# Graph attention, layer 1: two chunks per turn of the loop, TensorE links further ahead, PSUM shared out anew

### What is the reference?

```
xl = x @ W
e = leaky_relu((xl @ att_src)[src] + (xl @ att_dst)[dst], 0.2)
m = segment_max(e, dst)
e = exp(e - m[dst])
out = segment_sum(e / (segment_sum(e, dst)[dst] + 1e-16) * xl[src], dst) + bias
```

### What does the change do?

Each engine's turn in layer 1 handles a pair of chunks (p is a pair, i the chunk in it). Leaky ReLU, the search for the largest, the reduction of the turned maxima, exp of the weights and the sum over slots each take both chunks in one instruction; masks, running maxima, subtraction, rescaling and addition stay per chunk. `ps_lg` holds four pairs in four banks instead of four chunks, `pw` holds one pair, the sums of a pair share one bank, and the fade factors move from PSUM to SBUF. The maxima's turn is set four pairs ahead, their spread two. The windows `adw` go from 8 buffers to 4. Core of the diff:

```diff
         def _(pool):
...
-            def body(c, u, peeled):
-                pool.wait_ge(summed, c + 1 + LEAD)
-                gather(c + V, u, peeled and c + V == NC - 1)
-            over_chunks(pool, body, NC - V, V)
+            def body(p, v, peeled):
+                pool.wait_ge(summed, p + 1)
+                for i in range(2):
+                    gather(p * 2 + V + i, 2 * v + i, peeled and p * 2 + V + i == NC - 1)
+            over_chunks(pool, body, (NC - V) // 2, V // 2)
...
+            def sum_up(p, v):
+                pe.wait_ge(slots_summed, p + 1)
+                for i in range(2):
+                    for k in range(K):
+                        nc.tensor.matmul(ps_sum[:, i, 0:W], xg[:, 2 * v + i, k, 0:D], pw[:, i, k], start=(k == 0), stop=(k == K - 1))
+                    mm = nc.tensor.matmul(ps_sum[:, i, W:2 * W], ones, pws[:, i], start=True, stop=True)
+                mm.then_inc(summed, 1)
+
+            def body(b, v, peeled):
+                there = lambda ahead: not (isinstance(b, int) and not 0 <= b + ahead < NC // 2)
+                if there(2):
+                    spread_max(b + 2, (v + 2) % (V // 2))
+                if there(4):
+                    turn_top(b + 4, (v + 4) % (V // 2))
+                if there(1):
+                    sum_up(b + 1, (v + 1) % (V // 2))
+            for b in range(-4, 0):
+                body(b, b, True)
...
+            def weigh(p, v, j):
+                for i in range(2):
+                    base = known_base(nc, act, bases[j + i])
+                    act.wait_ge(shifted, p * 2 + i + 1)
+                    nc.scalar.copy(third[:, bass.ds(base, W)], newm[:, i]).then_inc(max_written, 1)
+                    nc.scalar.activation(fade[:, v % 2, i], fade[:, v % 2, i], ACT.Exp)
+                if not (isinstance(p, int) and p == 0):
+                    act.wait_ge(summed, p)
+                nc.scalar.activation(pw.rearrange("p i k w -> p (i k w)"), ps_lg[:, v % 4], ACT.Exp).then_inc(weighed, 1)
...
+            def body(b, v, peeled):
...
+                if there(5):
+                    logits(b + 5, (v + 5) % (V // 2))
+                if there(1):
+                    weigh(b + 1, (v + 1) % (V // 2), 2 * v + 2)
...
+            for b in range(-5, 0):
+                body(b, b, True)
...
+            def body(b, v, peeled):
...
+                if there(2):
+                    max_column(b + 2, ahead(2))
+                if there(4):
+                    leak(b + 4, ahead(4))
+                    find_off(b + 4, 0)
+                    mask(b + 4, ahead(4), 0)
+                    find_off(b + 4, 1)
+                if there(1):
+                    running = new_max(b + 1, ahead(1), 0, 2 * v + 2)
+                if there(4):
+                    mask(b + 4, ahead(4), 1)
+                if there(1):
+                    shift(b + 1, ahead(1), 0, running)
+                if there(0):
+                    window = rescale(b, v, 0, 2 * v)
+                    add_up(b, 0, window)
+                if there(1):
+                    running = new_max(b + 1, ahead(1), 1, 2 * v + 2)
+                if there(4):
+                    find_top(b + 4, ahead(4))
+                if there(1):
+                    shift(b + 1, ahead(1), 1, running)
+                if there(0):
+                    window = rescale(b, v, 1, 2 * v)
+                    add_up(b, 1, window)
+                if there(1):
+                    sum_slots(b + 1, ahead(1))
...
+            for b in range(-4, 0):
+                body(b, b, True)
+            over_chunks(dve, body, NC // 2, V // 2)
```

More of the change, by code:

```diff
@@ L993, in edges1 @@
         src_in = [sem(f"src1_in{i}") for i in range(2)]
-        ad_in = [sem(f"ad_in{u}") for u in range(U)]
+        ad_in = [sem(f"ad_in{u}") for u in range(4)]
         xl_in = m["rows_in"]
@@ L997, in edges1 @@
         summed_logit, leaky, off_ready, masked = sem("summed_logit"), sem("leaky"), sem("off_ready"), sem("masked")
-        largest, turned, column = sem("largest"), sem("max_turned_and_spread"), sem("max_column")
-        max_step, shifted = sem("max_step"), sem("shifted")
+        largest, turned, column = sem("largest"), sem("max_turned"), sem("max_column")
+        spread, max_step, shifted = sem("max_spread"), sem("max_step"), sem("shifted")
         weighed, summed, rescaled, added, set_up = sem("weighed1"), sem("summed1"), sem("rescaled"), sem("added1"), sem("set_up")
@@ L1007, in edges1 @@
         idx = sb("idx1", [P, 2, B * K], I32)
-        adw = sb("adw", [P, U, W])
+        adw = sb("adw", [P, 4, W])
         xg = sb("xg", [P, V, K, ROW1])
@@ L1011, in edges1 @@
         raw, off, pw = m["raw"], m["off"], m["pw"]
-        top = sb("top", [P, 2, W])
-        col = sb("col", [W, 2])
+        top = sb("top", [P, 2, 2, W])
+        col = sb("col", [W, 2, 2])
         newm = sb("newm", [P, 2, W])
-        drop = sb("drop", [P, 2, W])
+        fade = sb("fade", [P, 2, 2, W])
         pws = sb("pws", [P, 2, W])
         ps_lg = ps("ps_lg", [P, 4, G])
-        lg, fade = ps_lg[:, :, 0:K * W].rearrange("p b (k w) -> p b k w", w=W), ps_lg[:, :, K * W:(K + 1) * W]
+        lg = ps_lg.rearrange("p b (i k w) -> p b i k w", i=2, w=W)
         ps_tops = ps("ps_tops", [P, 2, G])
-        ps_top, ps_max = ps_tops[:, :, 0:P], ps_tops[:, :, P:P + W]
-        ps_sum = ps("ps_sum1", [P, 2, CE // 2])
+        ps_turned = ps_tops[0:W, :, 0:2 * P].rearrange("p b (i e) -> p b i e", i=2)
+        ps_max = ps_tops[:, :, 2 * P:2 * P + 2 * W].rearrange("p b (i w) -> p b i w", i=2)
+        ps_sum = ps("ps_sum1", [P, CE])[:, 0:4 * W].rearrange("p (i w) -> p i w", i=2)
         ps_iota = ps("ps_iota1", [P, G])[:, 0:W]
@@ L1035, in _, with load_window @@
             bases = base_registers(sp, regs, U, "sp1_base")
-            def load_window(u):
-                base = known_base(nc, sp, bases[u])
-                sp.dma_start(adw[:, u], m["ad_row"][bass.ds(base, W)].partition_broadcast(P)).then_inc(ad_in[u], 16)
+            def load_window(u, j):
+                base = known_base(nc, sp, bases[j])
+                sp.dma_start(adw[:, u % 4], m["ad_row"][bass.ds(base, W)].partition_broadcast(P)).then_inc(ad_in[u % 4], 16)
             load_src(0, 0)
             load_src(B * K, 1)
-            load_bases(sp, m, bases, 0)
+            load_bases(sp, m, bases[0:4], 0)
             sp.wait_ge(ad_copied, 1)
@@ L1048, in _ @@
             sp.wait_ge(ad_stored, 16)
-            for u in range(U):
-                load_window(u)
+            for u in range(4):
+                load_window(u, u)
             for g in range(1, NG):
@@ L1053, in _ @@
                 sp.dma_start(m["x1t_table"][:, at(g, G)], x1t[:, g]).then_inc(x1_stored[g // 5], 16)
-            def body(c, u, peeled):
[L1056 to L1060, removed]
+            def body(p, v, peeled):
+                c, u = p * 2, 2 * v
+                if u % U == 0 and not (peeled and c + 4 >= NC):
+                    load_bases(sp, m, bases[0:min(U, NC - 4 - c)] if peeled else bases, c + 4)
+                sp.wait_ge(summed_logit, p + 1)
+                if not (peeled and c + 4 >= NC):
+                    for i in range(2):
+                        load_window(u + i, u % U + i)
                 if u % B == 0 and not (peeled and c + 2 * B >= NC):
@@ L1063, in body @@
                     load_src((c - u) * K + (u // B + 2) * (B * K), u // B)
-            over_chunks(sp, body, NC, V)
+            over_chunks(sp, body, NC // 2, V // 2)
             for finished in m["used"]:
@@ L1080, in _, with body @@
                 gather(u, u)
-            def body(c, u, peeled):
-                pool.wait_ge(summed, c + 1 + LEAD)
-                gather(c + V, u, peeled and c + V == NC - 1)
-            over_chunks(pool, body, NC - V, V)
+            def body(p, v, peeled):
+                pool.wait_ge(summed, p + 1)
+                for i in range(2):
+                    gather(p * 2 + V + i, 2 * v + i, peeled and p * 2 + V + i == NC - 1)
+            over_chunks(pool, body, (NC - V) // 2, V // 2)
         @block.tensor
         def _(pe):
-            lead(pe, [summed], LEAD)
             nc.tensor.matmul(ps_tops[0:NB, 0, 0:P], both[:, :, 1], m["ident"][:], start=True, stop=True).then_inc(ad_turned, 1)
@@ L1124, in _ @@
             pe.wait_ge(row_kept, NG)
[L1125 to L1156, removed]
+            def turn_top(p, v):
+                pe.wait_ge(largest, p + 1)
+                for i in range(2):
+                    mm = nc.tensor.matmul(ps_turned[:, v % 2, i], top[:, v % 2, i], m["ident"][:], start=True, stop=True)
+                mm.then_inc(turned, 1)
@@ new lines, in spread_max @@
+            def spread_max(p, v):
+                pe.wait_ge(column, p + 1)
+                for i in range(2):
+                    mm = nc.tensor.matmul(ps_max[:, 1 - v % 2, i], col[:, v % 2, i:i + 1].to_broadcast([W, P]),
+                                          m["ident"][0:W, 0:W], start=True, stop=True)
```

(148 more changed lines are left out.)

### Where does the old version spend its time?

One profiled execution on the slowest core, in us unless ns is written; L12 is line 12 of the kernel. 1 busy time (PEld: TensorE's weight loads), 2 busy tenths in 40 slices (PEclk: granted clock), 3 DMA queues, 4 the chain that ended last, 5 costly groups with the idle time before them and its releaser, 6 DMA issues. The chain is left out here.

```text
span 4743.7 us, 77636 instructions
## 1 busy us (share of the span) xinstructions
PE 3855.8 (81%) x19682; PEld 3228.7 (68%) x19683; DVE 3151.6 (66%) x8278; ACT 1093.0 (23%) x4035; POOL 3393.5 (72%) x3437
## 2 busy tenths in 40 slices
PE   6898898888899898898888977777777777777778
PEld 5777777777787787777877755555555555555555
DVE  1787777676776777777546766666666666666657
ACT  3110000000010000000134433333333333333324
POOL 3577777777777777777457777777777777777752
PEclk9688778777777777878787555555555555555559
DMA  8566665665666666656323222222222222222224
GB/s 282 163 190 183 179 185 174 180 182 173 179 185 178 183 186 180 183 178 185 118 85 97 60 60 60 60 60 60 60 60 60 60 61 58 61 60 60 61 55 156
DMA packets 374944, 592.70 MB, mean 125 GB/s; under 512 B 150978, under 2 KB 203432, under 8 KB 373400
## 3 DMA queue, kind: packets, MB, share of 16 engines
q0 software_dynamic: 132880, 330.18, 25.8%
q1 hardware_dynamic: 241000, 254.83, 17.6%
q10 hardware_dynamic: 1008, 7.02, 0.4%
HBM read 551.16 MB, written 40.54 MB: 125 GB/s over the span
## 5 line engine op out<-in xcount | busy, mean ns | idle before, releaser
L393 POOL DMA_INDIRECT kv_g<-kv_table,idx x1661 | 1678.6, 1011 | 576.3 <-issue 493.0
L1075 POOL DMA_INDIRECT xg<-xl_table,idx x1661 | 1606.6, 967 | 518.6 <-issue 496.1
L1140 PEld LDWEIGHTS ps_sum<-pw,xg 128*128 128x128 f32 x3328 | 741.1, 328 | 165.0 <-DVE pws L1281 165.0
L1140 PE MATMUL ps_sum<-pw,xg 128*128 128x64 f32 x3328 | 819.3, 428 | 3.8 <-DVE pws L1281 2.2
L452 PE MATMUL ps_sum<-kv_g,hot 128*64 128x136 f32 x3328 | 613.5, 342 | 241.8 <-issue 240.0
L1127 PE MATMUL ps_tops<-ident,top 128*64 128x128 f32 x832 | 286.1, 448 | 542.8 <-DVE top L1253 542.6
L452 PEld LDWEIGHTS ps_sum<-kv_g,hot 128*64 128x64 f32 x3328 | 486.7, 169 | 310.1 <-issue 304.9
L438 PE MATMUL ps_pair<-w,eat 128*128 128x128 f32 x3328 | 619.4, 343 | 5.3 <-issue 5.3
L438 PEld LDWEIGHTS ps_pair<-w,eat 128*128 128x128 f32 x3328 | 526.8, 241 | 110.5 <-issue 70.8
L442 PE MATMUL ps_pair<-qw,hott 64*128 64x128 f32 x3328 | 588.0, 328 | 2.7 <-DMA qw<-q_table 2.7
L1239 DVE SCALAR_TENSOR_TENSOR ps_lg<-raw 128x256 f32<-128x256 f32 x416 | 183.2, 440 | 599.7 <-ACT raw L1188 592.8
(11 more groups left out here) (162 smaller groups left out, 4772.3 us busy)
## 6 DMA issues: line engine op xcount, KB each, us to landing
eat<-in_edges SPq DMA_DIRECT2D x416, 256.0 KB
local<-local_table SPq DMA_DIRECT2D x416, 128.0 KB
kv_g<-kv_table,idx POOLq DMA_INDIRECT x1661
xg<-xl_table,idx POOLq DMA_INDIRECT x1661, 2.5
qw<-q_table SPq DMA_DIRECT2D x416, 32.0 KB
adw<-ad_row SPq DMA_DIRECT2D x416, 32.0 KB, 3.6
kv_table<-kv_out SPq DMA_DIRECT2D x25, 512.0 KB, 2.6
xl_table<-xl SPq DMA_DIRECT2D x25, 264.0 KB, 2.6
```

Of the source, the lines that this page charges most:

```text
L393: nc.gpsimd.indirect_dma_start(out=kv[:, u, k, 0:2 * D], out_offset=None, in_=m["kv_table"], in_offset=bass.IndirectOffsetOnAxis(ap=idx[:, ...
L1075: nc.gpsimd.indirect_dma_start(out=xg[:, u, k], out_offset=None, in_=m["xl_table"], in_offset=bass.IndirectOffsetOnAxis(ap=idx[:, u // B, ...
L1140: nc.tensor.matmul(ps_sum[:, b, 0:W], xg[:, u, k, 0:D], pw[:, b, k], start=(k == 0), stop=(k == K - 1))
```

### How long did it take before?

| | |
|---|---|
| time, median of 3 (lowest, highest) | 4742.76 us (4730.82, 4758.85) |
| the profiled execution: time, span | 4745.49 us, 4743.7 us |
| busy share of the span: PE, VectorE, ScalarE, GpSimd | 81%, 66%, 23%, 72% |
| gathers of layer 1 | 1661, busy 1606.6 us, mean 967 ns |
| granted TensorE clock in the loop of layer 1 | 0.50 |
| layer 1's loop of chunks | about 2544 to 4611 us |

### Did it help?

Change in run time: +2.2%.

The changed kernel takes 4849.42 us (median, 4831.19 to 4862.6) against 4741.19 us: a ratio of 1.0218, 95% interval 1.0196 to 1.024. It is 108 us slower.

| stretch | before | after | difference |
|---|---|---|---|
| start of the first gather that waits for a sum | 2558.15 | 2564.84 | +6.7 |
| from there to the end of the last gather | 2032.3 | 2106.4 | +74.1 |
| from there to the end of layer 1's last addition | 21.0 | 45.9 | +24.9 |
| from there to the end of the kernel | 132.2 | 132.2 | 0 |

What follows compares the result with a forecast made beforehand. The prediction took layer 1's loop to be bound by GpSimd, which issues the gathers. Loop 0, start +10 and end +18 summed to +28 us, 4770 us, range 4750 to 4787.

Steps and rivals of the forecast that it cites:

- the ends of the stage: Start and end of layer 1's stage: the first sum comes later, more stays unsummed after the last gather; +10 and +18 us.
- The loop, +0 us: Layer 1's steady part: GpSimd's gather issue stays unchanged, wider VectorE operations only shorten work already waiting for data; about 0.
- The way named for a faster kernel: Layer 1's loop: less VectorE traffic or fewer waits bring all 1300 gathers to 0.94 us, saving 38 us; 4732 us.
- The start, +10 us: Layer 1's start: eight chunks instead of four pass the front half before the first sum, which covers two chunks; +10 us.
- The end, +18 us: After layer 1's last gather: five pairs remain unsummed at about 7.2 us each, roughly 40 us instead of 22; +18 us.
- Buffers handed back a pair at a time: Layer 1's loop: a pair has some 28 us to be summed and needs about 15, so gathers should not stall.

### Why was the prediction wrong?

Forecast were 4770 us (4750 to 4787), slower by 28 us; measured 4849.42 us, slower by 108. The direction was right, but it was forecast from the ends of the stage alone, which make up some 32 us of the 108. The term for the loop was wrong and carries the miss.

**The loop, +0 us.** The prediction held that nothing in the issue stream of the gathers changes except what one wait covers, so that wider VectorE operations only shorten work that is already waiting for data. This is the step that failed. GpSimd is the limit of the loop, as said, with 2.1 us of waits for TensorE between 3000 and 4400 us after the change; but the duration of its own instruction was taken as fixed, and it isn't. A gather takes 0.94 us, and longer if it meets the leaky ReLU of VectorE, which reads both its operands from SBUF. The change merged two of these, of 0.44 us each, into one of 0.68 us, and put it where a gather had begun 0.2 to 0.3 us earlier in 87 of 203 cases. Before the change such an earlier gather was safe: of 50 that began up to 0.3 us ahead of a leaky ReLU one was held up; after it, 118 were, and they make up 88.0 of the 108.6 us that the gathers lost to this instruction. The mean gather rose from 967 to 1012 ns, 74 us over 1661 gathers. This is the main cause of the outcome, and it is shown: with the second operand read from PSUM, the same width, place and waits, and other numbers in the logits, the changed kernel took 4736.47 us and its gathers 946 ns; with the merged instruction alone taken apart again it took 4764.08 us; with it moved behind its neighbour, 4788.39 us. How the loss divides between its length, its moment and its place directly behind another VectorE instruction was not separated.

**The way named for a faster kernel** was that less VectorE traffic or fewer waits would bring 1300 gathers of the loop from 0.969 to 0.94 us, for 38 us. (The loop has 1597 gathers; at 0.029 us each that would be 46 us.) The gap had been read off rightly as held-up gathers, and it was tied to VectorE in general. It hung on one instruction, which the profile shows if one goes from the mean to single gathers: in the loop of the kernel before, all 180 gathers over 1000 ns end 0.81 us after a leaky ReLU. That instruction's form should have been followed through the diff, where its width was doubled. With its second operand read from PSUM the kernel before took 4702.01 us, 33 us less; as its logits are then other numbers, this is the price of the operand and not a kernel to use.

The Trainium skill, "SBUF — State Buffer", section "Who interferes with whom", says that a VectorE instruction with two SBUF inputs contends with a GpSimd instruction that reads SBUF. By that rule, the trace agrees for the gathers, which read their row numbers from SBUF: the one that met the instruction took up to 1.78 us instead of 0.94, and with one of the two inputs in PSUM no gather was held up by it.

**The start, +10 us.** Eight chunks instead of four go through the first half before the first sum. GpSimd went on 6.7 us later than before, after a wait of 13.66 us instead of 7.53; counted from VectorE's first leaky ReLU of the stage, as the forecast was, it is 7.6 us (21.95 instead of 14.31). The forecast was right in kind, and 2.4 us too large.

**The end, +18 us.** Five pairs instead of five chunks are unsummed after the last gather. It was 24.9 us: a pair took 7.84 to 8.3 us, not 7.2. Exp doesn't follow directly on the sum of the pair before, since in VectorE's order the first addition stands ahead of the second running maximum and its subtraction, for which ScalarE waits. The two ends together were forecast at 28 us and were 31.6 us by the traces; the two kernels lie 34.5 us apart once both read the second operand of the leaky ReLU from PSUM.

**Buffers handed back a pair at a time** were forecast not to stall the gathers. That held: 2.1 us of waits for TensorE between 3000 and 4400 us. That ScalarE would wait for its windows of destinations, now with four buffers (330.9 us in the same stretch), was not foreseen. It costs nothing here, since ScalarE isn't the limit: with the second operand of the leaky ReLU read from PSUM it waited 309.4 us for them, and the gathers ran at their full rate.

### What carries over to other kernels?

When an engine is the limit, look at the spread of its instructions, not at their mean: 0.94 or 1.15 us is another finding than 0.967 us, and the end of the long ones points to what held them. While GpSimd issues gathers as it does here, see whether one operand of a long VectorE instruction can come from PSUM (113 us here, though with other numbers in the logits; a form that computes the same was not tried), or cut the instruction (85 us here). Merging two such instructions saved VectorE time that nobody waited for, and cost a gather up to 0.84 us for an instruction of 0.68. And more stages of lead in a pipeline are paid once at each end, here 32 us, so they must buy something in the middle.

### What did the runs show of the hardware that was not expected?

- A gather held up by the leaky ReLU ended 0.81 us after it, whenever it had started (8 in 10 within 806 to 812 ns before, 810 to 817 ns after). Undisturbed it takes 0.945 us; an estimate from the two is that some 0.13 us of its work is done when it is stopped, if none of it is done again.
- After the change a gather was held up even when it had started ahead of the VectorE instruction: the 87 that started 0.2 to 0.3 us ahead took 1673 ns in the mean, and none that started more than 0.28 us ahead was held up. Before the change the nine that started 0.2 to 0.3 us ahead took 941 to 949 ns. The leaky ReLU mostly began after VectorE had been idle before the change (434.9 us of idle time ahead of 274 of them), and follows directly on another instruction after it (0.0 us ahead of 132). With the leaky ReLU taken apart into two of the old width, gathers that had started up to 0.28 us ahead were held up too (one that started 0.28 us ahead took 1.19 us), which speaks against the width as the reason; that it is the idle time ahead, no run tested by itself.
- The gathers of layer 0 in the kernel before are held up as well: 201 of them over 1000 ns end a median of 0.82 us after the VectorE multiplication that weighs `kv_g` (0.67 us, both inputs in SBUF), and take 97.5 us more than the median gather. What that costs in time was not tried.
- The moment of meeting seems not to be random. The mean loss was 0.53 us for each 0.68 us instruction after the change (108.1 us over 203) and 0.09 us for each 0.44 us instruction before (36.1 over 410). Exchanging it with its neighbour, with the same work, brought the loss to 51.2 us. A plausible reason, only argued, is that the landing of a gather releases the work that leads to the next leaky ReLU, so that both keep step.
- A shorter instruction with two SBUF inputs hardly mattered: the rescaling of `acc`, which reads its factor from SBUF since the change (0.28 us each, 416 times), lengthened 11 gathers by 1.2 us in all, and 26 by 2.6 us where the leaky ReLU read its second operand from PSUM.
